# One weight piece of every routed expert held in bf16 in DRAM

**Trace summary.** How to read it: one execution, slowest core, us unless ns; L and a number is a source line. 1 busy time by engine, 2 the same in 40 slices (tenths; PEclk the granted TensorE clock), 3 DMA queues, 4 the chain that set the end, 5 groups by cost and what they waited for, 6 DMA issues and landing times.

```text
span 2283.7 us, 43175 instructions; the slowest of 8 cores (2210.6 to 2283.7 us)
## 1 busy us (share of the span) xinstructions
PE 2037.8 (89%) x17133; PEld 1698.8 (74%) x17133; DVE 947.0 (41%) x1514; ACT 303.3 (13%) x617; POOL 919.1 (40%) x919
## 2 busy tenths in 40 slices
PE   1699979889899999889899989998897999998798
PEld 0567666667778888778788878787786888875575
DVE  3753624222344444334344434443332223327677
ACT  5022211100010111001111111110110111111111
POOL 1310021444445555445455545454543555213221
PEclk8899999999999999999999999999999999999899
DMA  9961114898999587995996986695997343387784
GB/s 171 165 95 57 51 47 87 164 176 153 167 179 193 120 166 130 174 168 108 181 197 134 176 178 126 129 160 107 162 157 135 75 92 72 84 205 242 268 277 166
DMA packets 175860, 336.49 MB, mean 147 GB/s; under 512 B 55728, under 2 KB 121520, under 8 KB 161840
## 3 DMA queue, kind: packets, MB, share of 16 engines
q0 software_dynamic: 94768, 220.40, 53.0%
q1 hardware_dynamic: 80896, 113.33, 17.6%
HBM read 949.02 MB, written 78.64 MB: 450 GB/s over the span
## 4 chain that ended last, share of the span: by engine, by line
PE 65%; DMA 25%; DVE 3%; issue 3%; POOL 2%; SPq 2%; another core or an unknown queue 0%; ACT 0%; DVEq 0%; POOLq 0%; ACTq 0%
DMA wset<-w,ldidx 21%; PE ps_g L617 19%; PE ps_u L617 19%; PE ps_y L635 17%; PE ps_y L643 5%; DMA yk<-ys,slot_i 2%; SPq L362 1%; PE ps_s L720 1%; DVE acc L1466 1%; PE ps_y L565 1%; PE ps_s L691 1%; DMA ys<-ysb 1%; PE ps_s L695 1%; PE ps_s L699 1%; DMA xs<-x 1%
## 5 line engine op out<-in xcount | busy, mean ns | idle before, releaser
L518 POOL DMA_INDIRECT wset<-w,ldidx x423 | 442.3, 1046 | 744.3 <-PE ps_u L617 426.2
L1354 DVE TENSOR_TENSOR act<-sil,ps_u 128x512 bf16<-128x512 f32 x378 | 242.4, 642 | 881.7 <-PE ps_u L617 699.8
L635 PE MATMUL ps_y<-act,wset 128*128 128x256 bf16 x4136 | 489.5, 281 | 93.7 <-DMA wset<-w,ldidx 85.5
L635 PEld LDWEIGHTS ps_y<-act,wset 128*128 128x128 bf16 x4136 | 415.4, 101 | 159.7 <-issue 100.4
L617 PE MATMUL ps_g<-xT,wset 128*128 128x256 bf16 x4136 | 505.7, 275 | 25.4 <-DMA wset<-w,ldidx 24.5
L617 PE MATMUL ps_u<-xT,wset 128*128 128x256 bf16 x4136 | 500.0, 273 | 0.6 <-issue 0.6
L492 POOL DMA_INDIRECT xg<-xn,idx x376 | 370.9, 987 | 293.7 <-issue 283.0
L617 PEld LDWEIGHTS ps_g<-xT,wset 128*128 128x128 bf16 x4136 | 407.0, 99 | 85.8 <-issue 30.1
L617 PEld LDWEIGHTS ps_u<-xT,wset 128*128 128x128 bf16 x4136 | 406.0, 98 | 49.2 <-issue 1.0
L850 ACT ACTIVATE sil<-ps_g 128x512 f32<-128x512 f32 x378 | 212.2, 562 | 1565.3 <-PE ps_g L617 1114.8
L1370 DVE STREAM_TRANSPOSE ysb<-ps_y 128x512 f32<-128x512 f32 x188 | 129.4, 706 | 296.0 <-PE ps_y L635 264.2
(11 more groups left out here) (220 smaller groups left out, 1021.1 us busy)
## 6 DMA issues: line engine op xcount, KB each, us to landing
ys<-ysb SPq DMA_DIRECT2D x188, 256.0 KB
xs<-x SPq DMA_DIRECT2D x16, 512.0 KB, 15.1
y<-ysb SPq DMA_DIRECT2D x16, 512.0 KB
acc<-y SPq DMA_DIRECT2D x16, 512.0 KB
xo<-x SPq DMA_DIRECT2D x16, 512.0 KB
out<-xo SPq DMA_DIRECT2D x16, 512.0 KB, 3.1
wset<-w,ldidx POOLq DMA_INDIRECT x423
wset<-w POOLq DMA_DIRECT2D x6, 1024.0 KB
```

The lines of the kernel that those rows point to most:

```text
L518: gpsimd.indirect_dma_start(out=wset[:, o:o + w], out_offset=None, in_=w_d[b][:, :], in_offset=bass.IndirectOffsetOnAxis(ap=ldidx[:, r:r + ...
L635: return tensor.matmul(ps_y[(4 * m + j) % 3][:, q * NT:(q + 1) * NT], wset[:, o + q * 128:o + (q + 1) * 128], act[:, ic * NT:(ic + 1) * NT ...
L1354: vector.tensor_mul(act[:, 2 * k * n:2 * k * n + w], sil[j % 2][:, 0:w], ps_u[j % 2][:, 0:w]).then_inc(s_m, 1)
```

**Starting point.**

| what | value |
|---|---|
| time, median of 3 runs | 2282.37 us (2270.46 to 2286.67) |
| profiled execution, its own time | 2285.32 us |
| its span, slowest core (core 3) | 2283.7 us |
| spans of the 8 cores | 2210.6 to 2283.7 us |
| granted TensorE clock, core 3 | 0.959 |
| TensorE matmul busy | 2037.8 us, 89% |
| GpSimd busy | 919.1 us, 40% |
| chain that ended last: TensorE / DMA | 65% / 25% |
| of it DMA into `wset` by index | 21% |

**Task.**

```python
xn = _layernorm(x, axis=-1)
s = _L0_attn_ref(xn, ...)          # linear recurrence, state width 256
# _L0_ffn_ref:
topk_idx, topk_w = _gate(x, gate_w, gate_bias)
combine_w = (one_hot(topk_idx, E) * topk_w[..., None]).sum(1)
g = jnp.einsum('th,eih->tei', x, gate_proj)
u = jnp.einsum('th,eih->tei', x, up_proj)
act = jax.nn.silu(g) * u
y = jnp.einsum('tei,ehi,te->th', act, down_proj, combine_w)
y = y + jax.nn.silu(x @ shared_gate_w.T) * (x @ shared_up_w.T) @ shared_down_w.T
g = _silu(y)
x = x + s * g
```

**Patch.** A DRAM tensor `wb6` in bf16 holds the seventh piece (columns 22528 to 28159, half of the down projection) of the 16 routed experts. GpSimd fills it with 16 DMAs from DRAM to DRAM that cast, one released at each of the 16 gate-and-up groups (six to a tile) from the second shared tile on (a count of finished up projections). The indexed load of the seventh piece then reads `wb6` in place of the float32 tensor; its first use waits for all 16. The weights in DRAM are put in another order, the routed experts first, so that one row index serves both tensors.

```diff
@@ -42,6 +42,7 @@
 PIECE = [(4096 * k, 2048 * GIC[k]) for k in range(NG)] + [
     (WDO, 5632), (WDO + 5632, 2816), (WDO + 8448, 2816)]
 NP = len(PIECE)
+AHEAD = (6,)
 NEND = 4
 WEND = 4096 * NEND
 
@@ -95,6 +96,8 @@
     dvec_d = nc.dram_tensor("dvec", [1, H], F32, kind="ExternalInput")
     w_d = [nc.dram_tensor(f"w{b}", [NO * 128, n], F32, kind="ExternalInput")
            for b, (_, n) in enumerate(PIECE)]
+    wb_d = {b: nc.dram_tensor(f"wb{b}", [E * 128, PIECE[b][1]], BF16, kind="Internal")
+            for b in AHEAD}
     cf_d = nc.dram_tensor("cf", [128, NCF], F32, kind="ExternalInput")
     cr_d = nc.dram_tensor("cr", [128, NCR], F32, kind="ExternalInput")
     cb_d = nc.dram_tensor("cb", [128, 512], BF16, kind="ExternalInput")
@@ -256,6 +259,7 @@
     s_xst = [sem(f"s_xst{g}") for g in range(4)]
     s_ld = [sem(f"s_ld_{b}") for b in range(NP)]
     s_lend = [sem(f"s_lend{b}") for b in range(NEND)]
+    s_ahead = sem("s_ahead")
     s_bld = sem("s_bld")
     s_cld = sem("s_cld")
     s_dld = sem("s_dld")
@@ -462,7 +466,7 @@
             for g in range(4):
                 gpsimd.wait_ge(s_x[g], 64)
             for b, (o, w) in enumerate(PIECE):
-                gpsimd.dma_start(out=wset[:, o:o + w], in_=w_d[b][0:128, :]
+                gpsimd.dma_start(out=wset[:, o:o + w], in_=w_d[b][E * 128:(E + 1) * 128, :]
                                  ).then_inc(s_ld[b], 16)
             gpsimd.dma_start(
                 out=B_bf.ap().rearrange("p (h c) -> p h c", h=HC),
@@ -484,6 +488,11 @@
                             in_=xs[g][32 * s:32 * s + 32, :].rearrange(
                                 "p (b c) -> p b c", c=256)).then_inc(s_xst[g], 16)
 
+            for n, (b, e) in enumerate((b, e) for b in AHEAD for e in range(E)):
+                gpsimd.wait_ge(s_u, NG + n + 1)
+                gpsimd.dma_start(out=wb_d[b][e * 128:(e + 1) * 128, :],
+                                 in_=w_d[b][e * 128:(e + 1) * 128, :]).then_inc(s_ahead, 16)
+
             gpsimd.wait_ge(s_idx, 1)
 
             def gather(r, tb):
@@ -507,7 +516,7 @@
             gpsimd.wait_ge(s_ldi, 1)
             for g in range(4):
                 gpsimd.wait_ge(s_xst[g], 64)
-            rows_end = gpsimd.to_reg(NO * 128 - 1)
+            rows_end = gpsimd.to_reg(E * 128 - 1)
             for r in range(2):
                 for tb in range(TB):
                     gather(r, tb)
@@ -515,8 +524,11 @@
                 for b, (o, w) in enumerate(PIECE):
 
                     piece_used(M0 + r - 1, b)
+                    if r == 0 and b == AHEAD[0]:
+                        gpsimd.wait_ge(s_ahead, 16 * E * len(AHEAD))
                     gpsimd.indirect_dma_start(
-                        out=wset[:, o:o + w], out_offset=None, in_=w_d[b][:, :],
+                        out=wset[:, o:o + w], out_offset=None,
+                        in_=(wb_d if b in AHEAD else w_d)[b][:, :],
                         in_offset=bass.IndirectOffsetOnAxis(
                             ap=ldidx[:, r:r + 1], axis=0),
                         bounds_check=rows_end, oob_is_err=False
@@ -1613,8 +1625,8 @@
     gu_r = gate_up_cols(g_r, u_r)
     gu_s = gate_up_cols(sh_g, sh_u)
     cols = np.concatenate([
+        np.concatenate([gu_r, down_routed(d_r)], axis=2),
         np.concatenate([gu_s[0:1], down_shared(sh_d[0])], axis=2),
-        np.concatenate([gu_r, down_routed(d_r)], axis=2),
         np.concatenate([gu_s[1:2], down_shared(sh_d[1])], axis=2)]).reshape(NO * 128, S)
     ws = {f"w{b}": np.ascontiguousarray(cols[:, o:o + n])
           for b, (o, n) in enumerate(PIECE)}
@@ -1647,7 +1659,7 @@
     const("l16", np.tril(np.ones((16, 16)), -1).reshape(1, 256))
     const("rev4", np.array([[4, 3, 2, 1]]))
     const("rev16", 16 - np.arange(16)[None])
-    const("rows", (np.arange(16)[None] + 1) * 128 - FAR)
+    const("rows", np.arange(16)[None] * 128 - FAR)
     const("pcol", (p + FAR)[:, None])
     const("quarter", (p // 32)[:, None])
     const("part", p[:, None])
```

**After the run.** Slower: a run takes 3.5% more time than it did.

The kernel with the change took 2372.28 us (median of four runs, 2346.85 to 2526.28) beside 2284.52 us before. The ratio is 1.0351, 95% interval 1.0232 to 1.047: slower by 3.5%. Executions in which one die ran at a lower clock than the other are left out of every ratio here, while medians and ranges contain them.

A forecast was written before the change was run, and what follows sets the result against it. The prediction took the routed part to alternate between being bound by TensorE and by weight loads at expert changes. It summed 2282 - 50 - 5 + 10 = 2237 us, 8 in 10 between 2200 and 2285.

The forecast's parts named there:

- they slow the stores ... 10 us lost: Shared part: conversions slow the stores of the shared tiles and the single-buffered B projection, costing 10 us.
- a share of 0.15: From 171 to 228 us: DMA engines 0.15 busy while TensorE is busy, so conversions should fit before about 379 us.
- The conversions' own time: Before the first expert load: 16 conversions write 23 MB, about 130 us of the DMA engines at 177 GB/s.
- The gain in the routed part: Routed part: 50 us from shorter down projection weight waits, 5 us from shorter slow spells of TensorE.
- 65 were forecast: Seventh-piece loads, routed part: 4.1 us less per expert from a bf16 source, 65 us of queue time over 16 experts.
- The strongest way to the other side: Conversions at half rate, shared stores stall TensorE 30 us, first seventh piece 30 us late: 2295 us; slower by over 1%, 0.11.

**Why the prediction was wrong.**

The prediction said 2237 us, between 2200 and 2285; measured were 2372.28, outside the range and on the other side.

**The main cause.** The conversions from DRAM to DRAM kept the stores of the shared tiles from landing, and through one buffer and ScalarE's order this stopped TensorE. A 256 KB store of the B projection took some 30 us, one 64, ScalarE waited 182.0 us for its buffer instead of 8.5, and on core 3 the first routed matmul came 146.3 us later (139.7 in the mean of all cores). With the conversions made and the float32 weights still read, the loss ahead of that matmul was the same, 138.5 us. With only one conversion allowed in flight it fell to 17 us and the kernel took 2223.15 us, ratio 0.983 to the kernel before; with two in flight it was back at 134 us.

**The step that failed: "they slow the stores ... 10 us lost".** It set the free DMA time (a share of 0.15 while TensorE was busy) against the conversions' DMA time and found room. The room was there, the conversions were done by 396 us, but that says nothing of latency. The records show the DMA engines giving the software queue, which holds the conversions, and the queue of the stores turns: a turn of a conversion was a packet of 22.5 KB that took 3.26 us, while a store packet of 2 KB took 0.09. A 256 KB store has 9 packets on each engine, 8 of data and one for its semaphore, and while each of the first three was under way 9, 10 and 9 conversion packets per engine started: 9 x 3.26 = 29 us, however little the store carries. With three buffers instead of one, in a stretch where the store queue was never empty, 818 of its data packets went out beside 738 of the conversions. Three such stores and two of 512 KB fall due in each shared tile of some 35 us. The prediction named the single buffer, and left out that ScalarE waits for it in order, ahead of the silu that TensorE needs: a late store stops more than its own user. With three buffers some 30 of the 140 us came back and the stores then took up to 140 us, so it is the store queue that was too slow, and not only one buffer too few.

The Trainium skill, page "DMA: Bandwidth & Descriptors", section "Queues, rings and completion order", says that each DMA engine goes round the queues it has work for, a whole packet at a time. The 9, 10 and 9 conversion packets beside the 9 of a store agree with such turns. The same section of the Trainium skill gives 9 to 17 descriptors as typical for its packet; such a descriptor is taken here for what the profile's records, and this text, call a packet. By that a store's 9 would pass in one turn, behind at most the 4 or 5 of one conversion, some 13 us (an estimate, 4 x 3.26). Here it took 30, so for these stores a turn was a single one, and the measurement decides.

**The conversions' own time** was taken as 130 us, at the rate of the weight loads. They took 207 us of the 16 engines (1024 packets, mean 3.24 us), 111 GB/s written instead of 177. This made the bad stretch longer. With one in flight the same packets took 163 us (mean 2.54 us, the shortest 1.68); the last was issued at 369 us on core 3 and read by 382, so it still fitted ahead of the first use.

**The gain in the routed part** was taken as 50 + 5 us and was 47.8 in the mean of the cores (41.3 on core 3). Of the eight kernels here that read the bf16 tensor, seven had 47 to 63 us and one 36, so the 55 lies among them. The step behind it held in its sizes: a packet of the seventh piece took 938 ns in the median with the cast and 422 ns without, and all loads of that piece 154.1 and 81.7 us of the 16 engines, 72 saved where 65 were forecast. The waits of the down projection for weights fell from 85.5 to 23.3 us. Reading float32 again put the routed part back to within 0.8 us, in one run.

**The strongest way to the other side** was given as 2295 us: conversions at half the rate, stores that stall TensorE by 30 us, and a late seventh piece. Its first two parts were right in kind (the rate was 0.63 of the assumed one), the stall was over four times the 30 us, and the seventh piece was not late, since the stall also moved the first use back. Its chance of 0.11 for slower by over 1% was too low for a case in which no row showed how two queues share an engine.

**What stays open.** One for one, by packet, explains 22.5 KB with one, two and more in flight. It doesn't explain packets of 11.3 KB with several in flight (stores of 22 and 27 us where 11 and 15 would follow) nor those of 2.8 KB (11.7 us where 4 would follow). Smaller packets may go several to a turn, which no run here isolates: the kernels with smaller packets also had only 2 or 4 packets of a lone conversion under way at a time instead of 16, sent up to 1792 more packets of 4 bytes for each, and issued some conversions late. The kernel with 2.8 KB took 2254.17 us, ratio 0.9868, and which of these differences brought that isn't shown. GpSimd was held in all three for 86 to 114 us. It issued the eighth conversion, or with 11.3 KB the sixteenth, only when the packets of all before it had started. The next one would have brought the packets handed over from 14,448 to 16,512, or from 15,600 to 16,640, so that a limit in between would explain it; none was tried. Why a conversion packet took 3.26 us where the shortest with one in flight took 1.68 is open too. Of the 146 us on core 3, 96.8 + 26.3 are waits of TensorE for `act` and `bu_sb`, against 5.0 for `act` before (all from 140 to 560 us); the rest isn't split further, but TensorE's granted clock was 0.62 to 0.69 in the stalled stretches where it had been 0.95 to 1.00, so that its matmuls there ran partly at the lower of its two levels.

**What to carry to other kernels.**

Work that is moved into idle DMA time must be judged by the latency of what already runs there: find the small transfers that somebody waits for, and count their packets times the longest packet that can now stand between them. That product was right here for packets of 22.5 KB and too low for smaller ones. Try to issue bulk transfers in the background one at a time; here one semaphore wait made the same change go from 3.5% slower to 1.7% faster. And where an engine that runs in order waits for a buffer, price everything that stands behind that wait.

**What the runs showed of the hardware.**

- A second bulk transfer in flight on one queue brought nothing and cost the other queue its turns: 2344 us against 2223, with 115 GB/s delivered from 171 to 228 us against 134.
- A cast from DRAM to DRAM on all 16 engines was slower than the same cast into SBUF: 12.9 us (207 / 16) for a piece of 1.44 MB, where the indexed load from float32 took 8.6 us (154.1 / 18, the two shared ones included). Alone it wasn't: for 11.3 KB written, packets of both kinds took 849 ns at their shortest (the conversions cut to 11.3 KB, and the load in the kernel before).
- The more conversion packets were under way, the longer each took: for 11.3 KB 0.97 us with 5 at a time in the mean, 1.25 with 11, 1.72 with 15. So a full DMA share doesn't say that the engines themselves are the limit. With one conversion in flight, the 16 of them took 163 and 173 us of the 16 engines instead of 207.
- A DMA from DRAM to DRAM whose outermost dimension is 2 or 4 had 2 or 4 packets under way at a time, and 16 where that dimension is 128.
- GpSimd didn't get conversions of 512 and 256 runs out as they fell due: the seventh left at 182 and 184 us, the eighth at 269 and 275, when all packets of the first seven had started.
